# A vision tower on eight cores: order of row transfers, PSUM clearing, choice of queues, and a new sequence

### What is the reference?

```python
tokens = concat([class_token, patches @ W_map.T + b_map]) + positions
xh = (norm over the whole image)(tokens) * ln_w + ln_b       # 12 heads of 16
h = tokens + softmax(q @ k.T / 4) @ v                        # q, k, v per head
h = concat([cls_tok, h])                                     # 198 rows
h = h + fixed_point_attention(layernorm(h))                  # qfix: round and clip
probs = softmax(layernorm(h) @ router_w.T + router_b)        # 8 experts, 2 kept
h = h + sum over the two kept experts of w_e * (x @ expert_w[e].T + expert_b[e])
```

### What was edited?

Eight things. (1) `move.rows` of an image is to come after that of the image before. (2) `move.rows` and `move.heads` may be issued by SyncE or by ScalarE. (3) VectorE clears the four PSUM tiles at its start. (4) TensorE's first work is 22 short products with ones, 99 columns each, after the first tile is cleared, in place of 10 wide ones of 396 columns. (5) `fixed.z` waits for `setup.bp`. (6) Some durations in the planner's table are other numbers. (7) `SEQUENCE` is a new table in all its rows. (8) The first uses of the engines in the planner's clock begin at other times.

```diff
-    add("soft.pqk", "PE", (720, 900), "setup.wqk setup.ones embed.xT0 embed.xT1", "SS", "soft.lo0 soft.lo1")
+    add("soft.pqk", "PE", (960, 1140), "setup.wqk setup.ones embed.xT0 embed.xT1", "SS", "soft.lo0 soft.lo1")
...
-        add(f"move.heads{n}", "SP", (1950, 4100), f"move.qk{n // 2} fixed.psc5-{D_STACK}" + (f" move.heads{n - 1}" if n else ""))
+        either(f"move.heads{n}", {"SP": (1950, 4100), "ACT": (1950, 4100)}, f"move.qk{n // 2} fixed.psc5-{D_STACK}" + (f" move.heads{n - 1}" if n else ""))
...
-    add("move.rows", "SP", (2700, 4900), f"fixed.H2 experts.acc0@unit-{D_ROWS} experts.acc1@unit-{D_ROWS}")
+    either("move.rows", {"SP": (2700, 4900), "ACT": (2700, 4900)}, f"fixed.H2 move.rows-1 experts.acc0@unit-{D_ROWS} experts.acc1@unit-{D_ROWS}")
...
-    BEGIN = {"POOL": 8450.0}
+    BEGIN = {"POOL": 8600.0, "PE": 7300.0}
...
-    SWITCH, COLD = 100.0, 85.0
+    SWITCH, COLD = 40.0, 85.0
...
-        "embed.ptok0": "8T 52T 74T 179T 237T 369T 490T 564T",
-        "embed.ptok1": "19T 64T 85T 180T 259T 374T 499T 574T",
+        "embed.ptok0": "11T 47T 84T 166T 241T 340T 477T 568T",
+        "embed.ptok1": "14T 53T 85T 173T 258T 371T 484T 588T",
...
-        "move.heads0": "253S 323S 443S 588S 676S 865S 952S 994S",
+        "move.heads0": "238S 347S 469S 634S 689S 829A 932S 1001A",
...
-        "move.rows": "619S 575S 738S 782S 933S 1046S 1073S 1162S",
+        "move.rows": "500S 582S 759S 827S 918S 1021S 1120S 1138S",
...
-        "route.bn": "576D 739D 812D 1052D 1101D 1163D 1175D",
+        "route.bn": "583D 773D 850D 1042D 1121D 1150D 1165D",
...
-        FIRST_CONSTS, ONES_MADE, FIRST_FILLERS = len(fills), 2, 10
+        FIRST_CONSTS, ONES_MADE, FIRST_FILLERS = len(fills), 2, 22
...
-            wide = ones[:, 0:1].to_broadcast([T, 2 * ROWS])
-            for n in range(FIRST_FILLERS):
-                mm(tiles[n // 2 % len(tiles)][:, n % 2, 0:2 * ROWS], ones[:], wide, start=True, stop=True)
+            pe.wait_ge(banks_cleared, 1)
+            for _ in range(FIRST_FILLERS):
+                mm(tiles[0][0:T, 0, 0:T], ones[:, 0:T], ones[:, 0:T], start=True, stop=True)
+            pe.wait_ge(banks_cleared, len(tiles))
...
+                else:
+
+                    act.wait_ge(*done("setup.bp"))
                 copy(z16[:, c, :], bank(f"fixed.pz{2 * c}", i)[:, 0:ROWS], scale=2.0 ** -8)\
...
+            for tile in tiles:
+                v.memset(tile[:, :, 0:2 * ROWS], 0.0).then_inc(banks_cleared, 1)
             for rows in vB:
```

More of the change, by code:

```diff
@@ L88, in step_table @@
     for k in (0, 1):
-        add(f"move.x{k}", "ACT", (420, 4800), f"load.high{k}-{D_XT} load.low{k}-{D_XT} {'setup.x1@first' if k else ''} setup.addends@1 setup.rest@2")
+        add(f"move.x{k}", "ACT", (420, 4200), f"load.high{k}-{D_XT} load.low{k}-{D_XT} {'setup.x1@first' if k else ''} setup.addends@1 setup.rest@2")
         either(f"load.high{k}", {"ACT": (585, 690), "DVE": (680, 770)}, f"move.x{k} embed.ptok1-1")
@@ L119, in step_table @@
     for g in range(GROUPS):
-        add(f"soft.psc{g}", "PE", (630, 810), f"move.max{2 * g} move.max{2 * g + 1} soft.lo0 soft.lo1", "SS", f"soft.p{2 * g} soft.p{2 * g + 1}")
+        add(f"soft.psc{g}", "PE", (655, 835), f"move.max{2 * g} move.max{2 * g + 1} soft.lo0 soft.lo1", "SS", f"soft.p{2 * g} soft.p{2 * g + 1}")
         for p in (2 * g, 2 * g + 1):
@@ L124, in step_table @@
     for g in range(GROUPS):
-        add(f"soft.pz{g}", "PE", (700, 885), f"soft.p{2 * g} soft.p{2 * g + 1}" + (f" soft.pz{g - 1}" if g else ""), "G", f"soft.z{g}")
+        add(f"soft.pz{g}", "PE", (715, 900), f"soft.p{2 * g} soft.p{2 * g + 1}" + (f" soft.pz{g - 1}" if g else ""), "G", f"soft.z{g}")
         either(f"soft.z{g}", {"ACT": (232, 345), "DVE": (274, 365)}, f"soft.pz{g} soft.pzt-1")
@@ L151, in step_table @@
     heads = " ".join(f"move.heads{n}" for n in range(4))
-    either("move.qk0", {"SP": (520, 3400), "ACT": (520, 3400)}, f"qkv.hi move.heads3-{D_STACK}")
-    either("move.qk1", {"SP": (520, 3400), "ACT": (520, 3400)}, f"qkv.lo move.heads3-{D_STACK}")
+    either("move.qk0", {"SP": (520, 3400), "ACT": (460, 3400)}, f"qkv.hi move.heads3-{D_STACK}")
+    either("move.qk1", {"SP": (520, 3400), "ACT": (460, 3400)}, f"qkv.lo move.heads3-{D_STACK}")
     for n in range(4):
-        add(f"move.heads{n}", "SP", (1950, 4100), f"move.qk{n // 2} fixed.psc5-{D_STACK}" + (f" move.heads{n - 1}" if n else ""))
+        either(f"move.heads{n}", {"SP": (1950, 4100), "ACT": (1950, 4100)}, f"move.qk{n // 2} fixed.psc5-{D_STACK}" + (f" move.heads{n - 1}" if n else ""))
     add("qkv.vB", "ACT", (410, 533), f"qkv.v fixed.pz2-{D_V}")
     for p in range(PAIRS):
-        add(f"fixed.psc{p}", "PE", (120, 330), f"fixed.psc{p - 1}" if p else heads, "S", f"fixed.s{p}")
+        add(f"fixed.psc{p}", "PE", (170, 380), f"fixed.psc{p - 1}" if p else heads, "S", f"fixed.s{p}")
         add(f"fixed.s{p}", "ACT", (711, 840), f"fixed.psc{p} " + (f"fixed.f{p - 2}" if p >= 2 else f"fixed.f{p + 4}-1"))
@@ L166, in step_table @@
     for c in (0, 1):
-        add(f"fixed.z{c}", "ACT", (220, 342), f"fixed.pz{c + 1} fixed.zf-1")
+        add(f"fixed.z{c}", "ACT", (220, 342), f"fixed.pz{c + 1} fixed.zf-1 setup.bp")
     either("fixed.zf", {"DVE": (265, 360), "ACT": (400, 520)}, "fixed.z0 fixed.z1 fixed.pout-1")
@@ L211, in step_table @@
     for name, engine, took, after in (
-            ("x1", "DMA", (0, 4900), ""),
-            ("W_map0", "DMA", (4700, 4700), ""), ("W_map1", "DMA", (4100, 4100), "setup.W_map0"), ("addends", "DMA", (3400, 3400), "setup.W_map1"),
+            ("x1", "DMA", (0, 4200), ""),
+            ("W_map0", "DMA", (5700, 5700), ""), ("W_map1", "DMA", (1500, 1500), "setup.W_map0"), ("addends", "DMA", (5600, 5600), "setup.W_map1"),
             ("Wa", "DMA", (2000, 2000), "setup.addends"), ("rest", "DMA", (7500, 7500), "setup.Wa"), ("biases_e", "SP", (2400, 5000), "setup.rest"),
@@ L219, in step_table @@
         once.append((f"setup.{name}", {engine: took}, None, None, after.split()))
-    once.append(("move.W_e", {"ACT": (1400, 8000)}, None, None, ["setup.b16", "setup.bias1_b", "setup.rest"]))
+    once.append(("move.W_e", {"ACT": (1300, 7300)}, None, None, ["setup.b16", "setup.bias1_b", "setup.rest"]))
     for k in (0, 1):
@@ L589, in issued @@
     def issued(self, step, place, engines):
-        return {"SP": (600, 3800)} if step[:-1] == "move.x" and place < 2 else engines
+        return {"SP": (600, 1500 if place else 5000)} if step[:-1] == "move.x" and place < 2 else engines
     def home(self, step, place, fills):
@@ L739, in tower @@
         values_padded = sem("values_padded")
+        banks_cleared = sem("banks_cleared")
         high_written, low_written = sem("high_written"), sem("low_written")
@@ L1097, in part_to_scratch, with heads_from_scratch, rows_to_units @@
                 .then_inc((high_written, low_written)[part], 16)
+        def heads_from_scratch(engine, i, n):
+            half, s = divmod(n, 2)
+            engine.wait_ge(low_written if half else high_written, 16 * (i + 1))
+            if i >= D_STACK:
+                engine.wait_ge(*done(f"fixed.psc{PAIRS - 1}", i - D_STACK))
+            d = i % D_STACK
+            channels = scratch[d, 3 * half:3 * half + 3].rearrange("m p r -> (m p) r")
+            heads = channels[s * W:(s + 1) * W].rearrange("(n b e) r -> b e n r", b=2, e=DH)
+            slots = (half, half + 2) if s else (2 * half, 2 * half + 1)
+            for slot in slots:
+                for b in (0, 1):
+                    first = b * PART + slot * DH
+                    engine.dma_start(stB[first:first + DH, d, :, s, :], heads[b]).then_inc(heads_spread[d], 16)
+        def rows_to_units(engine, i):
+            engine.wait_ge(*done("fixed.H2", i))
+            for t, p, n, u, tile, q in runs_of(i):
+                if u >= D_ROWS:
+                    for a in range(2):
+                        engine.wait_ge(*done(f"experts.acc{a}", u - D_ROWS))
+                engine.dma_start(rows2[q:q + n, u % D_ROWS, tile, :], H2[p:p + n, i % D_H2, t, :])\
+                    .then_inc(rows_moved[i % D_H2], 16)
         @block.sync
@@ L1101, in _ @@
             all_rows = out.rearrange("i r d -> (i r) d")
-            def rows_to_units(i):
-                sp.wait_ge(*done("fixed.H2", i))
-                for t, p, n, u, tile, q in runs_of(i):
-                    if u >= D_ROWS:
-                        for a in range(2):
-                            sp.wait_ge(*done(f"experts.acc{a}", u - D_ROWS))
-                    sp.dma_start(rows2[q:q + n, u % D_ROWS, tile, :], H2[p:p + n, i % D_H2, t, :])\
-                        .then_inc(rows_moved[i % D_H2], 16)
             def maxima_to_rows(i, p):
@@ L1121, in maxima_to_rows @@
                                  nm[:, i % D_MAX, p, h, :].bitcast(F32)).then_inc(maxima_moved[i % D_MAX][p], 16)
-            def heads_from_scratch(i, n):
-                half, s = divmod(n, 2)
```

(18 more changed lines are left out.)

### What did one profiled run look like?

How to read it: one execution, slowest core, us unless ns; L and a number is a source line. 1 busy time by engine, 2 the same in 40 slices (tenths; PEclk the granted TensorE clock), 3 DMA queues, 4 the chain that set the end, 5 groups by cost and what they waited for, 6 DMA issues and landing times. The chain is left out here.

```text
span 307.1 us, 9050 instructions; the slowest of 8 cores (304.0 to 307.1 us)
## 1 busy us (share of the span) xinstructions
PE 268.7 (87%) x3306; PEld 216.2 (70%) x3306; DVE 237.1 (77%) x579; ACT 171.6 (56%) x320; POOL 80.6 (26%) x126
## 2 busy tenths in 40 slices
PE   8979897997898989999924989899999999999890
PEld 4867775876776775877822967677778786778890
DVE  3347798777799975589905479999788787889987
ACT  3054383476677973676622685777884748650300
POOL 7440443353532250043103022222112000032410
PEclk9997997598999975699985799999999999999997
DMA  7924213243614521330121132212244332200001
GB/s 164 277 60 120 40 44 82 47 164 63 133 18 66 88 43 27 64 71 3 43 40 43 22 67 35 43 22 44 42 87 74 76 58 57 76 18 22 26 26 31
DMA packets 39846, 19.43 MB, mean 63 GB/s; under 512 B 32475, under 2 KB 36919, under 8 KB 39803
## 3 DMA queue, kind: packets, MB, share of 16 engines
q1 hardware_dynamic: 32731, 11.83, 20.1%
q10 hardware_dynamic: 7072, 7.02, 8.2%
HBM read 13.89 MB, written 3.65 MB: 57 GB/s over the span
## 5 line engine op out<-in xcount | busy, mean ns | idle before, releaser
L1648 DVE TENSOR_REDUCE nm<-P 99x4 fp32r<-99x788 f32 x48 | 45.2, 971 | 3.1 <-PE P L1321 2.9
L1454 ACT ACTIVATE S<-P 99x792 int16<-99x792 f32 x48 | 38.7, 828 | 13.5 <-PE P L1348 11.6
L1480 ACT ACTIVATE PA<-P 99x792 f32<-99x792 f32 x48 | 38.4, 828 | 13.9 <-PE P L1337 13.2
L1834 DVE SCALAR_TENSOR_TENSOR acc<-P,gate,acc 128x192 f32<-128x192 f32 x91 | 36.5, 414 | 2.1 <-DVE gate L1814 0.3
L1212 PE MATMUL P<-W_map_high,XT_high 128*99 128x192 f32 x96 | 26.4, 275 | 1.9 <-DVE XT_low L820 1.1
L1213 PE MATMUL P<-W_map_low,XT_high 128*99 128x192 f32 x96 | 25.0, 260 | 0.0
L1214 PE MATMUL P<-W_map_high,XT_low 128*99 128x192 f32 x96 | 25.0, 260 | 0.0
L1358 PE MATMUL P<-SB,vB 99*32 99x198 f32 x384 | 23.6, 361 | 0.9 <-DVE acc L1834 0.8
L820 POOL TENSOR_TENSOR XT_low<-XT,XT_high 128x588 fp32r<-128x588 f32 x12 | 16.0, 1336 | 30.1 <-ACT XT_high L817 19.5
L1358 PE MATMUL P<-PA,xp 99*32 99x198 f32 x384 | 22.8, 353 | 0.0
L1252 PE MATMUL P<-We_high,xTC_high 128*128 128x384 f32 (+1 forms) x52 | 20.6, 397 | 1.7 <-POOL xTC_low L820 0.6
(11 more groups left out here) (191 smaller groups left out, 737.5 us busy)
## 6 DMA issues: line engine op xcount, KB each, us to landing
stB<-heads_scratch SPq DMA_DIRECT2D x128, 37.1 KB, 2.1
XT<-x_dram ACTq DMA_DIRECT2D x12, 294.0 KB, 3.4
heads_scratch<-parts ACTq DMA_DIRECT2D x12, 148.5 KB, 3.7
qk_high<-nm SPq DMA_DIRECT2D x96, 0.8 KB
SB<-w_e_dram ACTq DMA_DIRECT2D x1, 1536.0 KB, 6.3
XT<-x_dram SPq DMA_DIRECT2D x4, 294.0 KB, 7.5
out_dram<-acc SPq DMA_DIRECT2D x6, 192.0 KB, 2.0
heads_scratch<-parts SPq DMA_DIRECT2D x4, 148.5 KB, 3.3
```

What stands on the lines that cost most here:

```text
L1454: return nc.scalar.activation(dst, src, ACT.Copy, scale=scale)
L1480: nc.scalar.activation(PA[0:T, (PAIRS * i + p) % D_PARTS].rearrange("p h c r -> p h (c r)"), bank(f"soft.psc{p // 2}", i, p % 2)[0:T, :, 0 ...
L1648: v.tensor_reduce(nm[:, i % D_MAX, p], scores[:, :, :, 1:], AX.X, ALU.max, negate=True)\
L1834: v.scalar_tensor_tensor(acc[:, d, t, :], bank(f"experts.pe{u}", i)[:, o + e * W:o + (e + 1) * W], gate[:, i % D_XTC, t, 2 * q + e:2 * q + ...
```

### How fast was the old version?

| | |
|---|---|
| time, median of 2 runs | 313.25 us (311.91 to 314.6) |
| time of the profiled execution | 308.95 us |
| its span, slowest core | 307.1 us (all cores 304.0 to 307.1) |
| TensorE busy | 268.7 us, 87% |
| VectorE busy | 237.1 us, 77% |
| ScalarE busy | 171.6 us, 56% |
| GpSimd busy | 80.6 us, 26% |
| mean granted TensorE clock, by core | 0.913 to 0.919 |

### Did it help?

The kernel now needs 3.3% less time.

| | before | after |
|---|---|---|
| time, median | 310.58 us (309.12 to 314.6, 10 runs) | 301.05 us (298.92 to 312.54, 11 runs) |
| ratio of after to before | | 0.967, 95% interval 0.964 to 0.971 |
| span, slowest core | 307.1 us | 299.6 us |
| spans of all cores | 304.0 to 307.1 us | 292.6 to 299.6 us |
| mean granted clock, by core | 0.913 to 0.919 | 0.915 to 0.947 |

Faster by 3.3%, which is 10.2 us of 310.58 (0.0328 x 310.58). Busy times hardly moved (TensorE's hold its products with ones too, and the work done at a lower clock): TensorE's idle time in these two spans fell from 38.4 to 30.8 us.

A forecast was written before the change was run, and what follows sets the result against it. TensorE was taken as busiest (269 of 307 us), with the longest single hole due to the order of transfers. 9.8 + 2.5 + 1.5 = 13.8 us took 313.25 to about 299.5; predicted 299 us, range 291 to 307.

The forecast's parts named there:

- the whole 9.8 us wait: VectorE's wait for rows at the first unit's statistics: issuing image 0's rows first should remove all 9.8 us.
- 2.5 us for the half clock behind it: TensorE time lost to clock 0.50 and 0.60 in the 8 us after the hole: up to 3.6 us, 2.5 counted.
- 1.5 us for the short products with ones at the start: Gap before the first product (9.97 against weights ready at 7.72): short products release up to 2.2 us, 1.5 counted.
- the rest of the new sequence: All other reordering, with heads and rows issued by ScalarE: may open or fill waits; no net sum, range widened.
- The strongest way to no gain at all: New order opens an equally large hole, for instance ScalarE at a heads transfer: about 312 us; chance of within 2% 0.09.

### Why was the prediction right, and where it missed?

The main cause of the measured outcome is the order of the row transfers of images 0 and 1. The kernel before issued image 0's rows 13 us after image 1's (160.12 against 147.19 us), though they were ready at 130.3 us, and VectorE, and behind it every engine, stood 9.8 us at the first unit's statistics, which need both. Moving that one transfer forward in the kernel before took 310.8 to 300.05 us, ratio 0.960 (0.949 to 0.971), which holds the 0.967 of the whole change; moving it back in the kernel after gave 316.9 us, ratio 1.018 (1.010 to 1.025).

- The forecast took off the whole 9.8 us wait, and 2.5 us for the half clock behind it. Right in mechanism, and in size as far as it was measured: 12.3 us forecast, 12.4 measured with only this transfer moved, interval 9.0 to 15.8, which does not tell the 2.5 from nothing. The clock's part is shown by the traces instead: with only this transfer moved the window from 150 to 200 us has no time at half clock (granted clock 0.50) on any core, where the kernel before has 10.2 to 13.7 us, counted as twice the window's length times one minus its clock. In the whole change "the whole 9.8 us" did not go: 1.5 us of the wait is left, as the new sequence issues image 1's rows at 152.4 us, and the forecast had taken the 147.2 of the old one. The whole change took that window from clock 0.86 to 0.97, and TensorE's busy time in it from 38.0 to 47.2 us.
- The forecast took off 1.5 us for the short products with ones at the start. Wrong. With the start alone changed the kernel took 310.6 us, ratio 1.002 (0.998 to 1.006). The first product does start earlier, by 1.9 us in that kernel, but 0.2 us of it is left when TensorE waits for the placed weights at 21.85 us, and a longer stretch of half clock around 20 us turns it into 0.5 us later (first soft attention at 23.40 us instead of 22.88). The prediction read the gap ahead of the first product as time on the critical path, and did not follow the chain to the next common wait.
- The forecast gave the rest of the new sequence no net sum. Wrong in substance and near by luck. The loads of the experts' biases and of the class row moved behind 24 pieces of maxima, which opened a hole of 5.3 us at 57 us and cost 7.5 us (putting them back early in the kernel after gave 292.37 us, ratio 0.943, 0.934 to 0.952). Against that everything else that is new, the start included, is worth about 5.3 us, less surely. The forecast put both at nothing, and they nearly cancel.
- The strongest way to no gain at all, said the forecast, was that the new order opens a hole of its own. A hole came, of 5.3 us instead of 9.8, and not by a heads transfer on ScalarE but by loads on SyncE; it did not eat the gain. It could be read from the full table of places: the loads (`setup.biases_e`) go from place 49 to 199 while the class row of image 0 (`soft.H0`), which waits for them, stands at 156.

The sum was 13.8 us and the result 10.2. Of the 3.6 us missing, 1.5 is the start, which gave nothing by itself, and 2.2 the balance of the bias loads and the rest, 7.5 less 5.3 us. That this adds up is no proof, as the 5.3 is itself a difference of the same measurements, and the balance is of the size of the intervals. The predicted time came out closer (299 against 301.05 us) than the predicted gain, since the forecast started from 313.25 us, the median of two executions, and ten gave 310.58.

The clock fell with each long wait. Behind the 9.8 us wait of the kernel before, the 8 us from 166 us on ran at a granted clock of 0.50 and 0.60; behind the 11.6 us wait, with the rows late in the kernel after, TensorE ran at 0.50 to 182 us and at 0.57 in the four that follow. The Trainium skill ("TensorE: Matmul & The Clock Gate", section "HAM oscillation — how this bites in real kernels") says that waiting for a DMA lets the clock drop, so that the work after the wait begins cold. These two traces agree.

### What carries over to other kernels?

When a planner orders the work, compare its list of dependencies with the waits in the code. Each wait that it does not know of is a place where the next sequence can open a hole; two of them here were worth 12.4 and 7.5 us, and each took one number of the table to mend. A profile shows such a hole plainly: one long wait, once, for a DMA, and the queue's own timeline says what it issued instead. A gap ahead of an early instruction is worth only what is left of it at the next common wait.

### What did the runs show of the hardware?

A hole can cost more than its length. With the row transfers late in the kernel after, the wait grew from 1.5 to 11.6 us and the time by 15.6 us, by my estimate from the two intervals 13 to 18. The 5.3 us wait for the bias loads cost 7.5 us, but there the intervals don't exclude 5.3. The rest fits the half clock behind the wait, though no run held the clock fixed. With the rows late each of the eight cores has 13.6 to 20.5 us of half clock from 150 to 200 us, against 0 to 3.4 us in the kernel after; with the bias loads late each has 17.0 to 24.4 us from 62 to 100 us, against 3.4 to 6.8 us with them early. At half clock products take longer: the kernel after has 192-column products at half clock (1.2 GHz) at 25.2 us and at full clock (2.4 GHz) at 9.2 us.

```profile
9.15 0.25 PE L1214 MATMUL P<-W_map_low,XT_high 128*99 128x192 f32 x1
9.24 0.26 PE L1215 MATMUL P<-W_map_high,XT_low 128*99 128x192 f32 x1
...
25.19 0.37 PE L1214 MATMUL P<-W_map_low,XT_high 128*99 128x192 f32 x1
25.35 0.37 PE L1215 MATMUL P<-W_map_high,XT_low 128*99 128x192 f32 x1
```

Starts at half clock are 0.16 to 0.17 us apart, and at full clock 0.09. The Trainium skill ("TensorE: Matmul & The Clock Gate", section "Wait — 56ns, not 53.3ns?") gives columns divided by 1.2 GHz for the cold array and by 2.4 GHz plus about 2.5 ns for the warm one, 160 and 82.5 ns for 192 columns by my estimate; the trace has somewhat more in both cases, and the measurement decides.

Equal programs on equal data shapes do not get the same clock. In the profiled execution of the kernel after the cores spread by 7 us, the shortest at the highest clock and the longest at the lowest. The profiled one of the kernel before spread by 3 us, but that was chance: another execution of it spread by 10 us, from 298.7 us at clock 0.951 to 308.9 us at 0.911. This is the view by core of the kernel after:

```profile
core 4: 292.6 us, clock 0.947
...
core 7: 299.6 us, clock 0.915
```

At half clock core 4 spent 31 us (2 x 0.053 x 292.6) and core 7 51 us (2 x 0.085 x 299.6). Most of the 7 us arise between 43 and 60 us, where core 7 and three others run at half clock and core 4 and three others at the full one; by then core 7 is 5.2 us behind (its division of image 0 begins at 56.0 us, that of core 4 at 50.8). Why some cores keep the full clock there and others do not was not tried.
